# Edge counts made in the first layer's loop, one run of count scatters, and 32 gathers of each attention layer issued while maxima are found

### Which function is being tuned?

```python
edge_index = jnp.stack([src, dst])
x = layernorm(x + L0(x, src, dst, edge_weight))   # weighted sums over edges, then two dense products
x = layernorm(x + L1(x, edge_attr_3, edge_index)) # attention, 8 heads, edge features
x = layernorm(x + L2(x, edge_index))              # GCN, then two attention layers of 4 heads
x = layernorm(x + L3(x, src, dst))                # three GIN layers

def L0(x, edge_row, edge_col, w):                 # edge_row = src, edge_col = dst
    neigh = segment_sum(w[:, None] * x[edge_col], edge_row, N)
    return x @ w_self + neigh @ w_neigh + bias

def attention(h, src, dst):                       # per head
    e = leaky_relu(alpha_s[src] + alpha_d[dst])   # (8 heads: plus a term of the edge features)
    w = exp(e - segment_max(e, dst)[dst])
    return segment_sum(w * h[src], dst) / segment_sum(w, dst)

def gin(h, src, dst, ...):                        # GCN sums over edges in the same way
    agg = h + segment_sum(h[src], dst)
```

### Which lines change?

- The preparation of the adjacency (addresses and keys of the edges) moves from the end of the first layer's loop to the start of the kernel, before the sorting of edges into steps; its loads come first in the queue. `adj_x` and `adj_nf` have buffers of their own.
- The comparison of keys (4 + 1 ACT operations per quarter, one key load of 256 KB) moves from the first attention's look-up into the first layer's loop. The count itself, before four PE products per quarter, becomes one DVE reduction per quarter.
- Zeroing of `t_adj` moves from after the first layer's loop into it, one 25th in each of the first 25 turns.
- All 391 count scatters are issued in one run from the first look-up product on, with no wait between them.
- The first 32 gathers of each attention layer are issued when the scores are done, before the maxima are found.
- Loads of the look-up's rows wait for an earlier event than the scores.

```diff
 # SP queue, start
+            put(t_key[0:ET, :]..., adj_t, done("key_out"))        # after adj_rows, before the zeroing of t_neigh
+            put(t_key[ET:S, :], no_key, done("key_out"))
+            sp.wait_ge(*count("key_out", 32))
             with sp.Fori(0, L0IT) as i:
                 for q in range(L0N):
                     k, h = L0N * i + q, q % 2
+                    sp.wait_ge(*count("key_used", k + 1))
+                    sp.sem_inc(done("sp_go"), 1)
+                    sp.dma_start(wide_key[:, h, :], on_each(t_key, i * L0U + q * L0H, L0H)).then_inc(key_in[h], 16)
                     sp.wait_ge(*count("l0_hot", k + 1))
                     sp.wait_ge(*count("l0_eq", k + 1))
 ...
             def score_rows(k):
-                sp.wait_ge(*count(f"scores{k}", 1))
-                if k == 0:
-                    sp.wait_ge(*count("key_out", 32))
+                sp.wait_ge(*(count("l0n_ev", NT), count("gcnt_ev", NT), count("gat_in2", 1))[k])
 ...
 # POOL
             def adjacency():
-                pool.wait_ge(*count("adj_zero", 16 * NC))
+                pool.wait_ge(*count("adj_zero", 16 * NT))
+                pool.wait_ge(*count("counts", 1))
+                pool.wait_ge(*count("dst_mm", 3))
+                pool.sem_inc(done("pool_go"), 1)
                 for j in range(EDGES_T):
-                    if j % UN == 0:
-                        pool.wait_ge(*count("counted", j // UN + 1))
-                        pool.sem_inc(done("pool_go"), 1)
                     pool.indirect_dma_start(t_adj, bass.IndirectOffsetOnAxis(ap=adj_x[:, j:j + 1], axis=0), counts[:, j:j + 1],
                                             None).then_inc(adj_scat, 16)
             def gathers(g, tab, w, ready, n):
                 pool.wait_ge(*count(ready, n))
+                pool.wait_ge(*count("sc_dv", (UN // QU + 1) * (S // UN) * (g + 1)))
 ...
 # PE, look-up of the first attention layer
-                            pe.wait_ge(*count("key_eq", 4 * i + q + 1))
-                            for j in range(QU):
-                                to = GW + q * QU + j
-                                mm = pe.matmul(ps[:, 4, to:to + 1], key_eq[:, q % 2, j * P:(j + 1) * P], ones_b[:, 0:1], start=True, stop=True)
 ...
 # ACT: first layer's loop
+            def l0_evac(i, q):
+                k, h = L0N * i + q, q % 2
+                act.wait_ge(key_in[h], 8 * (k - h) + 16)
+                act.wait_ge(*count("key_eq", k + 1))
+                for j in range(L0H):
+                    last = act.activation(key_gap[:, j * P:(j + 1) * P], wide_key[:, h, j * P:(j + 1) * P], ACT.Abs,
+                                          bias=adj_nf[:, bass.ds(i * L0U + q * L0H + j, 1)])
+                last.then_inc(done("key_used"), 1)
+                act.wait_ge(*count("key_used", k + 3))
+                act.wait_ge(*count("counted", k + 1))
+                act.activation(key_eq[:, h, :], key_gap, ACT.Relu, bias=ones[:, 0:1], scale=-1.0).then_inc(done("key_eq"), 1)
+                act.wait_ge(*count("l0_pre", k + 3))
+                act.wait_ge(*count("l0_prev", k + 1))
+                act.activation(msg[...], ps[...], ACT.Copy).then_inc(done("l0_evac"), 1)
+            with act.Fori(0, NT) as i:
+                act.dma_start(by_source[:, :, bass.ds(i, 1), :].rearrange("p n c w -> p n (c w)"), nothing).then_inc(done("adj_zero"), 16)
                 for q in range(L0N):
-                    ...
-            for n in range(NC):
-                if n == 0:
-                    act.wait_ge(*count("zeroed", 1))
-                    act.wait_ge(*count("l0_scat_all", 1))
-                act.dma_start(t_adj...[n], ...).then_inc(done("adj_zero"), 16)
+                    l0_evac(i, q)
+            for q in range(L0N):
+                l0_evac(L0IT - 1, q)
 ...
 # ACT: look-up of the first attention layer
-                        act.wait_ge(key_in[q % 2], 16 * (2 * i + q // 2 + 1))
-                        for j in range(QU):
-                            last = act.activation(key_gap[:, j * P:(j + 1) * P], wide_key[:, q % 2, j * P:(j + 1) * P], ACT.Abs,
-                                                  bias=adj_nf[:, bass.ds(i * UN + q * QU + j, 1)])
-                        last.then_inc(done("key_used"), 1)
-                        act.wait_ge(*count("key_used", n + 3))
-                        act.activation(key_eq[:, q % 2, :], key_gap, ACT.Relu, bias=ones[:, 0:1], scale=-1.0).then_inc(done("key_eq"), 1)
 ...
+            def first_indices(g):                                  # between look-up and maxima; indices(g) then starts at turn 1
+                for h in range(AU // HU):
+                    index(g, 0, h)
 ...
 # DVE, first layer's loop
+                dve.wait_ge(*count("key_eq", k + 2))
+                dve.tensor_reduce(counted_f[:, now], key_eq[:, h, :].rearrange("p (u e) -> p u e", u=L0H), AX.X, ALU.add).then_inc(done("counted"), 1)
 ...
+            dve.wait_ge(*count("counted", L0K + 2))
+            dve.tensor_copy(counts[:, :], counted_f).then_inc(done("counts"), 1)
 ...
-                            if q == quarters - 1:
-                                dve.tensor_copy(counts[:, bass.ds(i * UN, UN)], ps[:, 4, GW:GW + UN]).then_inc(done("counted"), 1)
```

More of the change, by code:

```diff
@@ L89, in build @@
         carry_i = sb("carry_i", [P, CT], I32)
-        ones_b = sb("ones_b", [P, 2], BF16)
         src_x = sb("src_x", [P, S], I32)
@@ L124, in build @@
         attr_wb = sb("attr_wb", [AK, D], BF16)
-        carry = sb("carry", [8, S + 2])
-        carry2 = sb("carry2", [8, S])
+        adj_x = sb("adj_x", [P, S], I32)
+        adj_nf = sb("adj_nf", [P, S])
         carry_c = sb("carry_c", [SQ, SB, 8])
@@ L164, in build @@
         tmp = flat_a[:, 0:2048]
+        first_keys, last_keys = flat_a[0:8, 1536:1536 + S], flat_a[0:8, 1952:1952 + S]
+        carry, carry2 = flat_a[0:8, 4352:4352 + S + 2], flat_a[0:8, 4800:4800 + S]
         edge_keys = flat_h[0:SQ, 6272:6272 + 2 * SB * 8].rearrange("p (n b e) -> p n b e", n=2, b=SB)
@@ L179, in build @@
         pre4 = l0[:, 5660:5664]
-        adj_x, adj_nf = src_xf[:, :].bitcast(I32), ew_x
         flat_k = score_sb[:, NT * GW:NT * GW + 2 * S * 8]
@@ L192, in build @@
         no_key = flat_k[0:S - ET, 9 * EB * P:9 * EB * P + P]
-        wide_key = shared_sb[:, 4608:4608 + 2 * QU * P].rearrange("p (h e) -> p h e", h=2)
-        key_gap = shared_sb[:, 5632:5632 + QU * P]
-        key_eq = shared_sb[:, 6144:6144 + QU * P].bitcast(BF16).rearrange("p (h e) -> p h e", h=2)
+        counted_f = flat_k[:, 4800:4800 + S]
+        wide_key = shared_sb[:, 2176:2176 + 2 * L0H * P].rearrange("p (h e) -> p h e", h=2)
+        key_gap = shared_sb[:, 3200:3200 + L0H * P]
+        key_eq = shared_sb[:, 3712:3712 + L0H * P].bitcast(BF16).rearrange("p (h e) -> p h e", h=2)
         ring = {"gcn": shared_sb[:, 0:HOLD * GRP * CW // 2].bitcast(BF16).rearrange("p (r c w) -> p r c w", r=HOLD, c=GRP),
@@ L318, in _ @@
             put(te_last_i[:, :, :], a["dst2"].rearrange("(b q) e -> q b e", b=EB)[:, :, P - 1:P], done("ld_last"), allow_slow_non_contiguous=True)
[L319 to L323, removed]
             put(adj_d, a["dst2"].rearrange("(b q) e -> q b e", b=EB), done("ld_adj"))
@@ L333, in _ @@
                 done("ld_adj"), allow_slow_non_contiguous=True)
+            put(rows[:, :, :], a["rows"], done("ld_rows"))
+            put(vecs[:, :, :], a["vecs"], done("ld_vecs"))
+            put(attr_w[:, :], a["attr_w"], done("ld_attrw"))
+            put(weights[:, :, 0:D], a["L0_gnn_weight"].rearrange("(c p) n -> p c n", p=P), done("ld_w0"))
+            put(cols[:, :, :], a["x_cols"].rearrange("(c p) n -> p c n", p=P), done("ld_x"))
+            sp.wait_ge(*count("adj_rows", 1))
+            put(t_key[0:ET, :].rearrange("(b q) e -> q b e", b=EB), adj_t, done("key_out"))
+            put(t_key[ET:S, :], no_key, done("key_out"))
             sp.wait_ge(*count("zeroed", 1))
@@ L366, in _ @@
                 put(into.rearrange("p (t d) -> p t d", t=NT), t_neigh[k][0:NP, :].rearrange("(t p) d -> p t d", p=P), done(f"ld_neigh{k}"))
-            sp.wait_ge(*count("adj_rows", 1))
-            put(t_key[0:ET, :].rearrange("(b q) e -> q b e", b=EB), adj_t, done("key_out"))
-            put(t_key[ET:S, :], no_key, done("key_out"))
             for name, n in (("l0_pre", L0K + 2), ("l0_msg", L0K + 2), ("l0_sidx", L0K)):
@@ L395, in score_rows @@
                         if k == 0:
-                            sp.wait_ge(*count("key_used", 4 * i + q + 1))
-                            sp.sem_inc(done("sp_go"), 1)
-                            sp.dma_start(wide_key[:, q % 2, :], on_each(t_key, i * UN + q * QU, QU)).then_inc(key_in[q % 2], 16)
+                            sp.wait_ge(*count("scores0", 1))
                             sp.wait_ge(*count("enc_free", 4 * i + q + 1))
@@ L449, in _ @@
         def _(pool):
+            pool.memset(carry_i[:, :], -100000)
+            pool.memset(prev_i, -1).then_inc(done("carry_set"), 1)
```

(112 more changed lines are left out.)

### What does the profiler show before the change?

How to read it: one execution, slowest core, us unless ns; L and a number is a source line. 1 busy time by engine, 2 the same in 40 slices (tenths; PEclk the granted TensorE clock), 3 DMA queues, 4 the chain that set the end, 5 groups by cost and what they waited for, 6 DMA issues and landing times. The chain is left out here.

```text
span 6075.3 us, 64495 instructions
## 1 busy us (share of the span) xinstructions
PE 3532.9 (58%) x16041; PEld 2363.7 (39%) x16116; DVE 2928.2 (48%) x5611; ACT 1268.9 (21%) x2108; POOL 2755.8 (45%) x2402
## 2 busy tenths in 40 slices
PE   3666643555555345555664555364555539889796
PEld 2444433444444323334552332254333324444343
DVE  4555543354545655555485555767555581010203
ACT  0111110555555300001460000164000011020301
POOL 3888870244344166654475655255655521101010
PEclk8888876777777766667655667665667669999898
DMA  7777776332223132223452222154222212222120
GB/s 217 122 122 123 123 131 224 73 64 62 60 58 60 35 86 85 85 84 122 128 120 76 83 83 83 35 127 91 84 82 82 82 52 87 65 67 88 35 86 22
DMA packets 384233, 545.93 MB, mean 90 GB/s; under 512 B 80113, under 2 KB 298498, under 8 KB 383758
## 3 DMA queue, kind: packets, MB, share of 16 engines
q1 hardware_dynamic: 228605, 301.97, 18.7%
q0 software_dynamic: 133024, 219.83, 17.1%
q10 hardware_dynamic: 22512, 22.94, 1.1%
HBM read 438.37 MB, written 106.14 MB: 90 GB/s over the span
## 5 line engine op out<-in xcount | busy, mean ns | idle before, releaser
L738 PE MATMUL ps<-shared_sb,onehot 128*128 128x264 f32 (+1 forms) x2496 | 1045.0, 576 | 987.3 <-DVE accum L1408 508.8
L529 POOL DMA_INDIRECT shared_sb<-table,idx_a x1248 | 1181.6, 947 | 936.3 <-ACT idx_a L966 572.9
L738 PEld LDWEIGHTS ps<-shared_sb,onehot 128*128 128x128 f32 x2496 | 629.4, 276 | 1402.5 <-DVE accum L1408 699.3
L1408 DVE TENSOR_TENSOR accum<-accum,ps 128x264 f32 (+1 forms) x1248 | 535.3, 429 | 812.7 <-issue 443.9
L476 POOL DMA_INDIRECT t_neigh<-resid,idx_b x416 | 653.5, 1571 | 199.6 <-issue 95.8
L508 POOL DMA_INDIRECT t_adj<-counts,src_xf x391 | 374.4, 957 | 767.4 <-DVE counts L1311 643.0
L794 PE MATMUL ps<-score_sb,shared_sb 128*128 128x512 bf16 x3085 | 684.8, 381 | 26.0 <-DVE shared_sb L1431 22.3
L519 POOL TENSOR_SCALAR onehot<-iota,carry_d 128x512 bf16<-128x512 f32 x112 | 207.5, 1871 | 996.5 <-PE ps L805 890.9
L597 PE MATMUL ps<-score_sb,onehot 128*128 x832 | 278.1, 493 | 326.9 <-DVE onehot L1154 306.6
L794 PEld LDWEIGHTS ps<-score_sb,shared_sb 128*128 128x128 bf16 x3150 | 309.7, 98 | 395.2 <-issue 28.9
L499 POOL TENSOR_SCALAR onehot<-accum,iota_p 128x512 bf16<-128x512 bf16 x208 | 321.6, 1561 | 266.1 <-DMA accum<-t_drel 210.8
(11 more groups left out here) (290 smaller groups left out, 4950.1 us busy)
## 6 DMA issues: line engine op xcount, KB each, us to landing
score_sb<-t_adj SPq DMA_DIRECT2D x105, 640.0 KB, 3.9
accum<-t_drel SPq DMA_DIRECT2D x416, 128.0 KB, 4.4
accum<-t_hi SPq DMA_DIRECT2D x312, 128.0 KB, 3.8
accum<-t_src SPq DMA_DIRECT2D x104, 256.0 KB
shared_sb<-t_key SPq DMA_DIRECT2D x104, 256.0 KB
t_adj<-accum ACTq DMA_DIRECT2D x7, 3200.0 KB, 31.4
shared_sb<-t_adj SPq DMA_DIRECT2D x35, 640.0 KB, 8.2
shared_sb<-table,idx_a POOLq DMA_INDIRECT x1248
```

Of the source, the lines that this page charges most:

```text
L529: pool.indirect_dma_start(slots[:, u, 0:w], None, tab, bass.IndirectOffsetOnAxis(ap=idx_a[:, u:u + 1], axis=0)).then_inc(gath[h], 16)
L738: pe.matmul(ps[:, u % RING, 0:w], onehot[:, u % UN, :], slots[:, u, 0:w], start=True, stop=True).then_inc(step_mm, 1)
L1408: dve.tensor_tensor(to, to, bank.unsqueeze(1), ALU.add).then_inc(step_acc, 1)
```

### How fast was the old version?

| what | value |
|---|---|
| time, median of 3 runs | 6063.12 us |
| time of the profiled execution | 6077.12 us |
| span of the profiled execution | 6075.3 us |
| busy: PE, DVE, POOL, ACT | 3532.9, 2928.2, 2755.8, 1268.9 us |
| stretch of the first layer's loop | about 108 to 870 us |
| first layer's end to the first attention's look-up | about 870 to 1100 us |
| look-up of the first attention layer | about 1100 to 2053 us |

### What was predicted before the run?

The prediction took POOL's back-to-back scatters to bound the first layer's loop, with DMA nearing its limit. Its terms, 40 + 15 - 45 - 60 - 120 - 25 = -195 us, gave 5870 us, range 5700 to 6020 us.

### Did it help?

Slower: a run takes 1.2% more time than it did.

The changed kernel takes 6137.43 us (median of 6 runs, 6130.58 to 6149.24) against 6065.99 us (6 runs): a ratio of 1.0121, 95% interval 1.0108 to 1.0134. It is slower by 1.2%. Its profiled execution spans 6150.1 us, 74.8 us more than the 6075.3 us of before.

What follows compares the result with a forecast made beforehand.

Steps and rivals of the forecast that it cites:

- The look-up: First attention's look-up: compared keys leave ACT, counts leave PE; most stalls stay however the 391 scatters are spread; -60 us.
- The first loop: First layer's loop: added key loads and zeros bring the DMA engines near their limit; +40 us.
- The start: Start of the kernel: zeroing of the tables now waits for the edge keys; +15 us.
- After the first loop: First sum after the loop: its 54.02 us wait for tables shrinks without the matrix zeroing beside it; -45 us.
- The gathers: Attention layers: 32 gathers near 1.25 us each run under the maxima; 40 us for each of three layers, -120 us.
- Earlier loads of the look-up's rows: Look-ups: loading their rows earlier saves time; -25 us.
- The way to the other side: First loop's scatter chain a third longer (+250 us), look-up held up as now; near 6120 us; slower had chance 0.10.

### Why was the prediction wrong?

The main cause: the 391 count scatters, issued by POOL in one unbroken run of 520 us, held TensorE to one instruction per 1.40 us, so that eight quarters of the first attention's look-up took 448 us where they take 44 us undisturbed. The look-up grew from 939.4 to 1060.2 us, which is more than the whole loss of 74.8 us. With nothing changed but bursts of 16 scatters in place of the run, the look-up took 841.6 us and the kernel 5922.91 us, 2.3% faster than before the change; with a memset and a wait between any two scatters it took 572.3 us, as much as with the scatters left out (572.6 us).

Point by point, what was forecast and what came:

- **The look-up, forecast at -60 us, measured at +120.8 us. This step failed.** The prediction saw that bursts of scatters coincide with a stall that no visible engine ends, and held that 391 scatters cost the same however they are spread. They do not: a scatter cost the look-up 1.25 us in one run, 0.69 us in bursts of 16, 0.42 us in bursts of 4 and nothing with a pause after each. The hold set in 8 to 10 us behind the first scatter of the run and lasted some 20 us beyond the last of 391, so what matters is how long the runs are and how much pause lies between them. The moved work itself seems worth more than 60 us: with bursts of 16 in both, the changed kernel's look-up is 97.8 us shorter than that of the kernel before, though its bursts begin at another point of the turn.
- **The first loop, forecast at +40 us, measured at +40.7 us.** The mechanism, DMA engines near their limit, was right: they went from 77.7% to 92.0% busy, DVE waited 252.0 us for loads that had kept it waiting 3.8 us, and POOL, whose scatters bind the loop, waited 57.1 us for its own scatters to land in place of 20.9 us. The size was a guess that no row had been asked for, so that it fits to 1 us is luck. How much of it is keys and how much zeros was not tried.
- **The start, forecast at +15 us, measured at +5.0 us.** The zeroing of the tables did wait for the edge keys, but those were stored at 25.6 us, so its issue began 4.8 us later and took 54.18 us in place of 53.27 us.
- **After the first loop, forecast at -45 us, measured at -36.0 us.** The forecast took nearly all of the 54.02 us wait for the first two tables to be due to the zeroing of the matrix beside it. Without the zeroing 43.58 us of it stayed; the waits for the other two tables, of which nothing was expected, fell from 21.6 to 11.9 and 12.0 us.
- **The gathers, forecast at -120 us, measured at -63.0 us.** From the end of the look-up to the 33rd gather the three layers took 104.3, 80.4 and 80.5 us, then 83.0, 59.7 and 59.5 us: 21 us each, not 40. Up to the end of the adding-up 59.3 us of it are left. In the kernel before, only the first 8 gathers stood ahead of the adding-up; the other 24 ran beside it already.
- **Earlier loads of the look-up's rows, forecast at -25 us, measured at nothing.** From the end of one layer's adding-up to the next look-up took 196.7 and 110.6 us, then 197.2 and 111.0 us. The loads stand in their queue behind the store of the gather table, which waits for the same dense products.

The way to the other side that the prediction named asked for both an overloaded first loop (+250 us) and an unchanged look-up; the first did not happen, and the second was too kind. With its other terms it adds up to about 6138 us and not to the 6120 us that were given; that the measured time lies there is luck. Without the run's extra loss the change would have been a gain, if a smaller one than forecast: 5922.91 us with bursts of 16.

### What carries over to other kernels?

Take a stall that coincides with another engine's burst as a price that can grow with the length of the burst, until shown otherwise: read how far the stalled loop gets inside one burst, and ask what a longer burst would do, before its cost is taken as fixed. Indirect transfers that POOL issues back to back beside a loop of many small products want something between them: here a 128x400 memset and a wait between two took 487.9 us off the stage, and gave 41.8 us back behind it, because the slower run of scatters ended after the stage and held the next gathers up. Where the profile's releaser is unknown, take the start of whoever reads the product as PE's true end, and divide by PE's instructions: much the same time for each instruction, whatever its size, points at PE and not at the loads.

### What did the runs show of the hardware?

POOL's issuing of plain indirect scatters, one per 1.26 us (0.96 us and a gap of 0.30 us), let PE through at 1.40 us per instruction, with the DMA engines 4% busy. It did so with 128 rows and with 16, with an increment or a wait ahead of each, and not at all with 1.69 us from one to the next, nor with accumulating ones at 1.85 us. What holds PE stays open. It is not the issue alone, since PE was held for some 20 us after the last one with POOL and the DMA engines idle. Something that fills up when scatters come 1.26 us apart and has time to empty when they come 1.69 us apart would fit, and so would a path that the accumulating form does not take; they were not told apart.

The gathers, which POOL issues 1.25 us apart without a pause, seem to do the same. In the adding-up of the kernel after, DVE adds four products in 2.16 us when PE is ahead, and during a run of gathers it waits for PE before each one:

```profile
2271.96 2.16 DVE L1418 TENSOR_TENSOR accum<-accum,ps 128x265 f32 x4 [0.21 <-issue]
...
2285.05 0.95 POOL L531 DMA_INDIRECT shared_sb<-table,idx_a  x1 [0.30 <-issue]
2285.43 0.43 DVE L1418 TENSOR_TENSOR accum<-accum,ps 128x265 f32 x1 [2.42 <-PE ps L734]
...
2288.93 1.58 DVE L1418 TENSOR_TENSOR accum<-accum,ps 128x265 f32 x3 [3.07 <-remote]
```

No run tried this by itself; pauses between gathers are the next thing to try in those loops.

The Trainium skill, SBUF — State Buffer, section "Who interferes with whom", says "PE and ACT never wait on anyone." It speaks of SBUF's ports; read as leave to put anything beside PE it does not hold here, by the 56.0 us of a quarter against 5.5 us, and the measurement decides.

The window that the profile gives to such a scatter hardly depends on the rows: with 16 in place of 128 its mean was 993 against 991 ns, its median 855 against 959 ns, and the 391 of them took 522 and 521 us. The Trainium skill, Perfetto Trace Analysis, section "DMA Instruction — SWDGE (GPSIMD)", says that the window ends when the descriptors are written and not when the data has moved; the trace agrees in that 32 packets of the scatters' queue still moved after the last window had ended at 1654.5 us.

The granted clock followed: 0.53 in the eight held quarters, so mostly at 1.2 GHz, with PE at one instruction per 1.40 us, and 1.00, which is 2.4 GHz, over the look-up with pauses. The clock is not what held PE: at its lower level the eight products of the first group (L674) count 3.03 us, at the higher one 1.62 us, and all 160 products of the eight quarters count 61.57 of the 448 us.
